# The subtraction that makes the low half of layer 1's output moves from POOL to DVE

## What was changed

`split1_lo` moves from POOL's program to DVE's, and is called there right behind `split1_hi` of the same unit, in both parts. Its two calls on POOL go. Semaphores and buffers stay.

```diff
         @block.gpsimd
-            def split1_lo(u, par):
-
-                pool.wait_ge(s_h1h, u + 1)
-                nc.gpsimd.tensor_tensor(h1l[:, par], z1[:], h1h[:, par].bitcast(F32),
-                                        ALU.subtract).then_inc(s_h1l, 1)
...
-                    if some(u0 + i):
-                        split1_lo(u0 + i, i % 2)
...
-                    split1_lo(t * E + e, e % 2)
...
         @block.vector
+            def split1_lo(u, par):
+
+                dve.wait_ge(s_h1h, u + 1)
+                nc.vector.tensor_tensor(h1l[:, par], z1[:], h1h[:, par].bitcast(F32),
+                                        ALU.subtract).then_inc(s_h1l, 1)
...
                     if some(u0 + i):
                         split1_hi(u0 + i, i % 2)
+                        split1_lo(u0 + i, i % 2)
...
                     split1_hi(u, e % 2)
+                    split1_lo(u, e % 2)
```

## The computation

```
x = x + gnn(layernorm(x), adj, ...)      # x: 128 x 128 x 256 float32
# ffn on h = layernorm(x), E = 8 experts, D = H = 256, _bn a fixed per-column scale and shift
w = softmax(mean(h, axis=0) @ Wr + br)   # mean over the batch, one weight per row and expert
h = relu(_bn(einsum('bfd,edh->bfeh', h, W1) + b1))
h = relu(_bn(einsum('bfeh,ehk->bfek', h, W2) + b2))
y = einsum('bfeh,ehd->bfed', h, Wo) + bo
x = x + einsum('bfed,fe->bfd', y, w)
```

## Where the time went without the edit

| | |
|---|---|
| median of 3 runs | 2595.03 us (2593.89 to 2599.26) |
| the profiled execution | 2592.95 us, span 2591.1 us |
| PE busy | 2406.6 us (93%) |
| DVE busy | 1879.9 us (73%) |
| ACT busy | 1043.6 us (40%) |
| POOL busy | 1034.9 us (40%) |

### Its profile

One profiled execution on the slowest core, in us unless ns is written; L12 is line 12 of the kernel. 1 busy time (PEld: TensorE's weight loads), 2 busy tenths in 40 slices (PEclk: granted clock), 3 DMA queues, 4 the chain that ended last, 5 costly groups with the idle time before them and its releaser, 6 DMA issues.

```text
span 2591.1 us, 31782 instructions
## 1 busy us (share of the span) xinstructions
PE 2406.6 (93%) x10329; PEld 1925.5 (74%) x10329; DVE 1879.9 (73%) x2742; ACT 1043.6 (40%) x1567; POOL 1034.9 (40%) x612
## 2 busy tenths in 40 slices
PE   4888988888888888999999999999999999999998
PEld 2666666666666666788888888888888888888887
DVE  6655555555555555467888888888888888888886
ACT  3555555555555555534333323333332233233332
POOL 5654544545444445444323323322332232233332
PEclk7999999999999999999999999999999999999999
DMA  4333333322332332300222222222222222222221
GB/s 136 113 126 122 115 117 118 122 112 106 119 117 108 123 114 110 134 33 33 66 73 82 74 82 73 82 65 73 82 74 81 74 81 68 72 82 82 73 65 49
DMA packets 95490, 235.31 MB, mean 91 GB/s; under 512 B 8154, under 2 KB 48258, under 8 KB 95362
## 3 DMA queue, kind: packets, MB, share of 16 engines
q1 hardware_dynamic: 94066, 232.98, 25.5%
q10 hardware_dynamic: 1296, 0.66, 0.1%
HBM read 120.36 MB, written 113.25 MB: 90 GB/s over the span
## 4 chain that ended last, share of the span: by engine, by line
PE 89%; DVE 6%; issue 4%; POOL 1%; ACT 1%; DMA 0%; ACTq 0%; DVEq 0%; POOLq 0%
PE bank L1044 27%; PE bank L1037 26%; PE bank L1039 26%; PE bank L1026 4%; DVE prod L799 2%; PE bank L1013 1%; PE bank L1029 1%; PE bank L1027 1%; PE bank L1123 1%; DVE bn L774 1%; DVE xl L834 1%; DVE t_ring L818 1%; DVE logit L799 0%; DMA edge_raw<-L_gnn_out_edge_bias_dram 0%; ACTq L574 0%
## 5 line engine op out<-in xcount | busy, mean ns | idle before, releaser
L597 ACT ACTIVATE z<-bank,bn_shift,bn_scale 128x512 f32<-128x512 f32 x1024 | 780.7, 780 | 1212.9 <-PE bank L1044 1000.3
L484 POOL TENSOR_TENSOR h1l<-z,h1h 128x1024 fp32r<-128x1024 f32 x256 | 674.2, 2634 | 1412.4 <-DVE h1h L842 1412.4
L842 DVE CAST h1h<-z 128x1024 fp32r<-128x1024 f32 x256 | 178.7, 698 | 592.0 <-PE bank L1044 583.0
L1037 PE MATMUL bank<-h1h,w_hi 128*128 128x512 f32 x1024 | 419.9, 410 | 0.6 <-ACT z L597 0.6
L1037 PE MATMUL bank<-xh,w_hi 128*128 128x512 f32 x1024 | 407.0, 397 | 5.8 <-issue 2.8
L1039 PE MATMUL bank<-h1h,w_lo 128*128 128x512 f32 x1024 | 409.0, 399 | 0.0
L1039 PE MATMUL bank<-xh,w_lo 128*128 128x512 f32 x1024 | 405.7, 396 | 0.0
L1044 PE MATMUL bank<-xl,w_hi 128*128 128x512 f32 x1024 | 329.4, 404 | 70.4 <-DVE xl L834 70.4
L885 DVE TENSOR_TENSOR z<-z,w_bcast 128x1024 f32<-128x1024 f32 x136 | 338.1, 2486 | 10.9
L1044 PE MATMUL bank<-h1l,w_hi 128*128 128x512 f32 x1024 | 323.8, 398 | 0.0
L1044 PEld LDWEIGHTS bank<-xl,w_hi 128*128 128x128 f32 x1024 | 198.2, 195 | 117.5 <-DVE xl L834 76.9
(11 more groups left out here) (109 smaller groups left out, 3106.0 us busy)
## 6 DMA issues: line engine op xcount, KB each, us to landing
z_scratch<-z SPq DMA_DIRECT2D x120, 512.0 KB, 2.6
z2d<-z_scratch SPq DMA_DIRECT2D x120, 512.0 KB, 3.4
x_in<-x_scratch SPq DMA_DIRECT2D x49, 512.0 KB, 4.5
x_ring<-in_x_dram SPq DMA_DIRECT2D x32, 512.0 KB, 4.3
x_scratch<-x_ring SPq DMA_DIRECT2D x32, 512.0 KB, 3.4
x_scratch<-t_ring SPq DMA_DIRECT2D x32, 512.0 KB, 3.0
out_dram<-x_in SPq DMA_DIRECT2D x17, 512.0 KB, 5.8
x_def<-x_scratch SPq DMA_DIRECT2D x15, 512.0 KB, 5.1
```

The source lines that it names most:

```text
L484: nc.gpsimd.tensor_tensor(h1l[:, par], z1[:], h1h[:, par].bitcast(F32), ALU.subtract).then_inc(s_h1l, 1)
L597: nc.scalar.activation(z, bank[:, (b0, b1)[c], :], ACT.Relu, bias=bn_shift[:, layer, i:i + 1], scale=bn_scale[:, layer, i:i + 1]).then_inc ...
L842: nc.vector.tensor_copy(h1h[:, par], z1[:]).then_inc(s_h1h, 1)
L1037: nc.tensor.matmul(dst, w_at(w_hi, n, e, c, h), hi[:, rows], start=(first and c == 0), stop=False)
```

## Measured

Run time went up by 1.7%.

| | before | after |
|---|---|---|
| median | 2594.46 us (2591.05 to 2599.26, 4 runs) | 2638.66 us (2635.88 to 2643.06, 4 runs) |
| ratio, 95% interval | | 1.0171 (1.0149 to 1.0192) |
| span of the profiled execution | 2591.1 us | 2633.9 us |

What follows compares the result with a forecast made beforehand. PE was taken to bound the second part, while the first, where PE waits for DVE's xl, decides. The terms 17 + 8 - 5 = +20 us gave 2615 us, range 2588 to 2630 us.

Steps and rivals of the forecast that it cites:

- the addition into acc would come free when norm2 ends and meet the gate products: Step 3 of odd slots: three gate products pass, the fourth is met; xl 6.95 us behind the cast instead of 5.80.
- That is 1.15 us more PE waiting, 15 times: 17 us: First part, odd slots: PE waits 1.15 us longer for the later xl, 15 times, 17 us in all.
- the waits for the sum of the messages: Step 1 of every slot: PE waits 0.2 to 0.3 us before the second messages, 31 times, 8 us.
- Steps 1 and 2 of the odd slots: First part: they add 2.5 us and remove about as much stall, counted as nothing.
- The head: Start of the kernel, where POOL is busiest: may give back some 5 us.
- The second part: PE bounds it at nine tenths or more, full clock; DVE gains room, PE next to nothing.
- The way named to the other side: Addition misses gate products, 0.8 us relief in 15 slots, messages' slack holds: 2583 us; with milder forms under one in four.
- the forecast 0.8 us: Step 3 of an odd slot gets 0.8 us shorter by the lost gate-product stall, were POOL then quiet.

Runs made afterwards that it cites:

- the two other kernels that have none of them: Addition into acc early, subtraction on POOL, against the kernel before: 2641.97 us; subtraction behind the messages' sum in steps 0 and 1, against the addition held back: 2591.78 us.
- the kernel from which 6.7 us of short waits were taken: Against the kernel with the addition held back: DVE's subtraction in steps 0 and 1 stands behind the sum of the messages; 2591.78 us.

## Afterwards

### Why the prediction missed

The measured outcome has one main cause: with the subtraction gone from its program, POOL starts its addition into acc as soon as norm2 has written the tile, instead of behind the subtraction of the next step. That addition (2.4 us) then stalls DVE in two places that PE waits for: a gate product in step 3 of the odd slots, and the cast at the start of the odd slots. With the subtraction on DVE and this addition alone put back to its old place the kernel took 2590.95 us instead of 2638.66. With the addition alone moved early, and the subtraction left on POOL, it took 2641.97, against 2595.36 without.

- That the addition into acc would come free when norm2 ends and meet the gate products was forecast and is what happened: one product lasts 2.55 us instead of 0.48, and xl, the low half that PE waits for, is done 7.06 us behind the cast. Forecast were 6.95, against 5.80 before.
- The step that failed is the price put on this: "That is 1.15 us more PE waiting, 15 times: 17 us". The wait for xl itself was right (17.7 us more over 27 of the 32 slots, 14 of them odd, 1.26 us each), but it stood for the whole cost. The time of PE outside its waits grew by 13.3 us, and no term of the sum had that. An estimated 8.4 of them are half clock: behind the longer waits PE ran about 5 us at half clock in each odd slot, instead of 3.1 and 4.1 in turn. The other 5 go with 27 new short waits: the kernel with the addition held back has these waits too, and there it is 6.6 us, against less than 1 in the two other kernels that have none of them.
- The second step that failed is the price of the waits for the sum of the messages (DVE's instruction ahead of PE's second messages). They were put at 0.2 to 0.3 us in all slots, 8 us. The even slots have 0.2, but the odd ones 0.9 to 1.1, 16.4 us in all over these 27 slots: the early addition of the even slot meets a second instruction, the cast in step 0 of the odd slot behind it (1.47 us instead of 0.69). With the addition held back they are 0.2 to 0.35 us in every slot, 6.7 us in all, so that much is DVE's own work and the other 9.7 us the collision. The collision had been looked for in one kind of slot only.
- Steps 1 and 2 of the odd slots were counted as nothing: right, the waits for the first half of xl sum to 58.7 us against 59.3.
- The head, the slots ahead of slot 3, was to give back 5 us; it gave 2.2. The last two slots cost 3.8 us.
- The second part was to give next to nothing; it gave 5.2 us, and moved alone it made the kernel 0.20% faster (ratio 0.9980, 0.9970 to 0.9989). DVE's stall there was real (the weighting of z fell from 2486 to 1234 ns), and PE's rare idle time went with it: in the 1200 us from 1350 to 2550 us PE was busy for 1197.17 us before and 1199.57 after. Which wait of PE it was isn't shown.
- Put together: 20 us were forecast and 44 came, outside the range. The direction came from the right mechanism; its size was under half, because one collision was priced by its wait alone and the other was not seen. The rest nearly cancels: the head gave 2.8 us less than forecast, the last two slots cost 3.8, and the second part gave 5.2 that were not in the sum. The way named to the other side, that the addition misses the gate products, was also real: with the addition held back step 3 of the odd slots lost the forecast 0.8 us (a wait for xl of 4.16 us instead of 4.98), and the kernel was 0.16% faster than before.

The Trainium skill, SBUF — State Buffer, section "Who interferes with whom", says that a VectorE instruction with two SBUF inputs contends with a GpSimd instruction that reads SBUF, and that "issue order, not op shape, decides who blocks". The traces agree on both: a gate product, with two SBUF inputs, is stalled, and every DVE instruction shown stalled started after POOL's, the gate products by 0.24 to 0.27 us, and those ended about 0.3 us after it. In the runs, too, the time went by which instruction starts first, and not by the sum of the work on each engine.

### What to carry to other kernels

An instruction taken off an engine's program is also an ordering taken away: list what stood behind it, find when each of those becomes free, and lay that over the other engines' critical stretches, in every kind of slot. Where DVE and POOL share work, one wait that keeps POOL's uncritical instruction out of DVE's critical stretch can be worth more than the work that is moved (48 us here, for one wait). When a wait of PE is priced, the time outside it has to be looked at as well: here 33.5 us of added waits came with 13.3 us more outside the waits, an estimated 8.4 of them at half clock. That isn't a fixed rate: the kernel from which 6.7 us of short waits were taken lost more to half clock, not less.

### What the runs showed of the hardware

- DVE got 314.2 us more work and its busy time fell by 7 us: 256 subtractions of 1.23 us on DVE took the place of as many of 2.63 us on POOL, many of which had stalled DVE. The time rose all the same.
- A DVE cast from SBUF to SBUF is stalled by POOL as the two-input instructions are (0.69 to 1.47 us, and on average 1.68 us for the cast to h2h before the change). The messages' sum, which reads one operand from PSUM, was not: 0.87 us for a pair with POOL's subtraction running beside it (before) and without (after).
- The clock did not follow the length of the last wait alone. Behind a first wait of 4.20 us the four transposes took 1.06 us in the changed kernel and 0.66 us in several slots of the kernel with the addition held back, both with half clock soon after. Removing 6.7 us of short waits left the time where it was (2591.78 against 2590.95 us), with 0.92 of the clock granted in place of 0.95 from 200 to 1000 us.
